# Two weight transposes moved into the free halves of the score banks, and the probabilities' low parts made ahead of the side work's at three tiles

## What was changed

In the loop's rounds, `Wq` (side work of tile 13) and `Wk` (tile 14) are written to banks 4 and 5 of a list of eight, the second banks of `sc0` and `sc1`, instead of the `gp` banks 0 and 1. What was kept for the last round in `free` (a wait for the exponentials up to tile 11 before a score bank is first used) is written for any round. Since `Wq` and `Wk` no longer use banks 0 and 1, `Wv` (bank 0) now follows `FT` there, and `AV11` (bank 1) follows `AV00`. On VectorE, at tiles 13 to 15 of all rounds, `low_p` of tile s - 3 is issued ahead of the low parts of the side work that ended at tile s - 1 (`FT` and `AV00` at 13, `Wq` at 14, `Wk` at 15; in the last round the pieces that stand there). The number and sizes of the computing instructions stay the same.

```diff
-        TILE_BANKS = [0, 1, 0, 1, 0, 1, 0, 1, 1, 0, 0, 1, 0, 1, 0, 1]
+        TILE_BANKS = [0, 1, 0, 1, 0, 1, 0, 1, 1, 0, 0, 1, 4, 5, 0, 1]
 
         LOWS_FIRST = (6, 9)
+        PROBS_FIRST = (13, 14, 15)
...
-            return Round(LAST if isinstance(u, int) else ROUND, banks8 if isinstance(u, int) else banks4, START.n + u * ROUND.n, START.na + u * ROUND.na,
+            return Round(LAST if isinstance(u, int) else ROUND, banks8, START.n + u * ROUND.n, START.na + u * ROUND.na,
                          START.nd + u * ROUND.nd)
...
                     if s >= 1 and s not in SUMS_LAST:
                         recip(u, s - 1)
+                    if s in PROBS_FIRST:
+                        low_p(u, s - LAG)
                     if s >= 1 and s not in LOWS_FIRST:
                         low(finished(s - 1, r), r)
-                    if s >= LAG:
+                    if s >= LAG and s not in PROBS_FIRST:
                         low_p(u, s - LAG)
...
-                    pe.wait_ge(exp_done, 2 * NT * PAIRS - {4: 4, 5: 4, 6: 1, 7: 0}[r.order.bank[name]])
+                    pe.wait_ge(exp_done, 2 * NT * r.u + 2 * NT - {4: 4, 5: 4, 6: 1, 7: 0}[r.order.bank[name]])
...
             def heads(u, r):
-                r.groups = NTG * u
+                r.u, r.groups = u, NTG * u
```

## What the kernel has to compute

```python
x = L0_attn_x                                    # (1, 1024, 256)
xn = _layernorm(x, axis=-1)
k = jnp.einsum('ihd,bpd->biph', W_K, x)          # here x is xn; 16 heads of 128
q = jnp.einsum('ihd,bpd->biph', W_Q, x)
v = jnp.einsum('ihd,bpd->biph', W_V, x)
scores = jnp.einsum('biph,biqh->biqp', k, q)
masked = scores * mask - 1e10 * (1.0 - mask)     # causal
attn = jax.nn.softmax(masked / jnp.sqrt(d_head), axis=-1)
z = jnp.einsum('biqp,biph->biqh', attn, v)
out = jnp.einsum('df,bqf->bqd', W_O, z_flat)
x = x + out + ffn(xn)                            # then the second layer
...
```

## Where the time went without the edit

| what | value |
|---|---|
| time, median of 3 | 721.54 us (721.17 to 722.53) |
| profiled execution, its own time | 723.24 us |
| span of the profiled execution | 721.4 us |
| TensorE matmul busy | 673.1 us (93%) |
| VectorE busy | 525.5 us (73%) |
| ScalarE busy | 379.5 us (53%) |
| GpSimd busy | 197.4 us (27%) |
| chain that ended last | PE 77%, DVE 13%, ACT 4%, issue 3% |

### Profiler output for the unedited kernel

How to read it: one execution, slowest core, us unless ns; L and a number is a source line. 1 busy time by engine, 2 the same in 40 slices (tenths; PEclk the granted TensorE clock), 3 DMA queues, 4 the chain that set the end, 5 groups by cost and what they waited for, 6 DMA issues and landing times.

```text
span 721.4 us, 13881 instructions
## 1 busy us (share of the span) xinstructions
PE 673.1 (93%) x4290; PEld 601.8 (83%) x4290; DVE 525.5 (73%) x1292; ACT 379.5 (53%) x832; POOL 197.4 (27%) x305
## 2 busy tenths in 40 slices
PE   3599999999999999999999999999999878999997
PEld 2488888879888988888788879888988857999997
DVE  5767778667876777676778667876776978776774
ACT  3545646563765466465737563774457654232322
POOL 2323302310331133023202410430134184142313
PEclk9879999999999999999999999999999989999999
DMA  8400200010001001000200020010014109757330
GB/s 290 161 1 16 63 1 0 15 62 0 15 7 55 0 15 38 23 0 15 62 0 0 15 62 0 15 32 1 1 35 120 29 1 194 142 159 135 52 63 20
DMA packets 40254, 34.50 MB, mean 48 GB/s; under 512 B 4994, under 2 KB 39074, under 8 KB 39970
## 3 DMA queue, kind: packets, MB, share of 16 engines
q1 hardware_dynamic: 40226, 34.15, 18.5%
HBM read 24.18 MB, written 9.96 MB: 47 GB/s over the span
## 4 chain that ended last, share of the span: by engine, by line
PE 77%; DVE 13%; ACT 4%; issue 3%; POOL 1%; DMA 0%; DVEq 0%; ACTq 0%
PE gp L1446 12%; PE gp L1448 11%; PE gp L1447 11%; PE tp L1452 8%; PE sc L1496 4%; PE sc L1497 4%; PE sc L1499 4%; PE sc L1783 4%; PE tp L1446 3%; PE tp L1448 2%; PE tp L1447 2%; DVE pT1l L1151 2%; PE tp L1568 2%; PE gp L1452 2%; ACT pT1h L873 1%
## 5 line engine op out<-in xcount | busy, mean ns | idle before, releaser
L701 POOL TENSOR_SCALAR prob<-prob,rinv 128x1024 f32<-128x1024 f32 (+7 forms) x128 | 96.0, 752 | 199.4 <-DVE rinv L1143 199.4
L864 ACT ACTIVATE prob<-sc,nmax 128x1024 f32<-128x1024 f32 (+7 forms) x128 | 95.7, 748 | 91.6 <-DVE nmax L1138 91.6
L1138 DVE CUSTOM_DVE_ANT_1 sc<-sc,mask 128x1024 f32<-128x1024 f32 (+1 forms) x64 | 66.0, 1032 | 37.1 <-PE sc L1499 37.1
L1452 PE MATMUL tp<-ident,prob 128*128 128x128 f32 x576 | 85.0, 275 | 6.1 <-DVE pT1l L1151 4.5
L1452 PEld LDWEIGHTS tp<-ident,prob 128*128 128x128 f32 x576 | 67.4, 140 | 19.2 <-DVE pT1l L1151 10.9
L1151 DVE TENSOR_TENSOR pT1l<-tp,pT1h 128x512 fp32r<-128x512 f32 (+3 forms) x128 | 69.3, 583 | 1.4
L873 ACT ACTIVATE pT1h<-tp 128x512 fp32r<-128x512 f32 (+3 forms) x128 | 59.6, 522 | 19.8 <-PE tp L1452 19.8
L1446 PE MATMUL gp<-pT1h,vh 128*128 128x512 f32 (+2 forms) x128 | 50.1, 391 | 2.6 <-DVE vl L1083 1.9
L1448 PE MATMUL gp<-pT1h,vl 128*128 128x512 f32 (+2 forms) x128 | 46.0, 360 | 0.0
L1447 PE MATMUL gp<-pT1l,vh 128*128 128x512 f32 (+2 forms) x128 | 45.9, 358 | 0.0
L873 ACT ACTIVATE pT0h<-tp 128x512 fp32r<-128x512 f32 (+1 forms) x64 | 26.5, 441 | 36.6 <-PE tp L1452 36.5
(11 more groups left out here) (510 smaller groups left out, 2067.9 us busy)
## 6 DMA issues: line engine op xcount, KB each, us to landing
qk_scratch<-stagh SPq DMA_DIRECT2D x16, 256.0 KB, 3.5
st_q<-qk_scratch SPq DMA_DIRECT2D x16, 192.0 KB, 5.1
st_k<-qk_scratch SPq DMA_DIRECT2D x16, 192.0 KB, 5.8
raw_q<-in_L_attn_W_Q_dram SPq DMA_DIRECT2D x8, 256.0 KB, 2.6
raw_k<-in_L_attn_W_K_dram SPq DMA_DIRECT2D x8, 256.0 KB, 2.8
raw_v<-in_L_attn_W_V_dram SPq DMA_DIRECT2D x8, 256.0 KB, 3.0
raw_q<-in_L_attn_W_O_dram SPq DMA_DIRECT2D x8, 256.0 KB, 2.5
qk_scratch<-stagl SPq DMA_DIRECT2D x8, 256.0 KB, 3.2
```

The source lines that it names most:

```text
L701: nc.gpsimd.tensor_scalar(prob[s % 4][:, 0:w], prob[s % 4][:, 0:w], rinv[:, s % 4:s % 4 + 1], 1.0, ALU.mult, ALU.mult).then_inc(pn_done, 1)
L864: nc.scalar.activation(prob_view(prob[s % 4], TILE[s]), score_view(sc[s % 2], TILE[s]), ACT.Exp, scale=-1.0, bias=nmax[:, s % 4:s % 4 + 1] ...
L1138: nc.vector.tensor_tensor_reduce(score_view(sc[s % 2], i), score_view(sc[s % 2], i), mask_view(i), -1.0, 3e38, ALU.add, ALU.min, nmax[:, s ...
L1452: last = nc.tensor.transpose(g[:, k * P:(k + 1) * P], b, idn)
```

## A guess before measuring

TensorE, busy 93%, was taken to set the end, with two waits a round worth 8 us at most; about 0.8 us left in place of 1.14 saves 7 x 0.34 = 2.4 us, giving 719.1 us, range 716.8 to 721.5.

## Timing with the edit

The edit saved 0.7% of the run time.

| | before | after |
|---|---|---|
| time, median | 721.72 us (721.17 to 722.53, 4 runs) | 716.96 us (715.83 to 717.09, 4 runs) |
| ratio after / before | | 0.993, 95% interval 0.9912 to 0.9947 |
| profiled execution, own time | 723.24 us | 717.07 us |
| its span | 721.4 us | 715.2 us |
| TensorE matmul busy | 673.1 us (93%) | 670.7 us (94%) |

The change takes 4.8 us (0.7%) off. The forecast was 719.1 us: it lies 2.1 us above the measured time, and the gain that it forecast, 2.4 us, is half of the measured one.

A forecast was written before the change was run, and what follows sets the result against it.

The forecast's parts named there:

- What bounds the kernel: Whole span: TensorE sets the end, busy 93%; in a loop round it hardly waits outside two waits, 0.63 and 0.51 us.
- removing the wait ahead of the query weights gains nothing by itself: Loop rounds: the new bank removes the 0.63 us wait, but TensorE comes 0.6 us sooner to tile 12's, where VectorE limits.
- The term for VectorE's order: VectorE, tiles 13 onward: 0.67 us of query weights out of the way less 0.33 us idle, low part 0.34 us sooner.
- the gain of the banks was the visible wait alone: Loop rounds: the new bank removes the query weights' 0.63 us wait for FT's low part; no other bank gain was named.
- the ceiling: Seven loop rounds: all of both TensorE waits, 7 x 1.14 = 8 us, is the most that could be gained.
- the work behind covers the later low parts: Behind the changed stretch: TensorE's three microseconds of attention sums should cover the side work's later low parts.
- The way to slower: Tiles 14 and 15: idle time repeats, row maxima and exponentials slip, TensorE waits 0.3 us more a round, 723.6 us; slower 0.07.

## Looking back

### Why the prediction was wrong in size

The gain was about twice the forecast, mainly because the new bank of the key weights, to which the prediction gave no term, is worth 2.6 us of the 4.6 us.

**What bounds the kernel: right, but with one wait too few.** The prediction said that TensorE sets the end and waits in each loop round at two places of the stretch, for the low part of FT (a feed-forward piece) ahead of the turned query weights, and for a probabilities' low part ahead of tile 12's transposes. TensorE's path through this stretch became 0.63 us shorter and the round 0.66 us, 4.6 us in seven rounds of the measured 4.8 us. But TensorE waited at a third place too, below. The longer wait of 1.05 us, which the prediction put outside the stretch, is that of the same stretch in the last round, ahead of tile 11's transposes. It fell to 0.57 us, and nothing of that is left two pieces on: the transposes behind tile 12's start 5.94 us after tile 10's, where they started after 5.87 us before.

**That removing the wait ahead of the query weights gains nothing by itself, as TensorE only waits later: right in effect, wrong in place.** With only the query weights' transposes moved to another bank and VectorE's old order, the kernel took 721.57 us against 721.60 us. The prediction put the wait that takes over at tile 12's transposes. It is at tile 11's, which wait for tile 10's low part: with both new banks and VectorE's old order they wait 0.96 us, and tile 12's keep the 0.5 us they had.

**The term for VectorE's order, 0.67 us of query weights less 0.33 us of idle time, 0.34 us a round: right.** Tile 12's transposes start 0.29 us sooner (4.35 against 4.64 us after tile 10's), VectorE does idle for 0.34 us at tile 13, and with the order added to the new banks the loop went from 467.4 to 465.4 us, 2.0 us where 2.4 us were forecast. The idle time was not to be saved by undoing the order there: with VectorE's order at tile 13 put back, and tiles 14 and 15 left new, that idle time was gone and a round was 0.29 us longer, as with no new order at all: VectorE then idled 0.63 us at tile 14. Tile 13's order gives tile 10's low part sooner, so tile 11's transposes start 0.48 us sooner, and with them ScalarE's copy of tile 11, for which VectorE otherwise waits. And with tile 13's order alone the kernel took 721.66 us against 721.65 us, for then the query weights' low part, 0.67 us, stands ahead of tile 11's. The new order at some of the tiles is worth nothing or costs time; at all of them it gives 0.29 us a round.

**The step that failed: the gain of the banks was the visible wait alone.** The prediction read two waits with brackets, took their 8 us as the ceiling, and gave the new bank of the key weights no term at all. That bank is over half of the result, 2.6 of 4.6 us, and the main cause of what was missed. Before, the first attention sum of the second head (AV11) used the bank of the key weights' transposes and waited for their low part, ready at 353.42 us. It started at 353.55 us, 0.70 us after the value weights' transposes began; freed, it starts 0.36 us after them. With only the key weights moved to a score bank, and VectorE's order and the other banks as before, the kernel took 718.49 us against 721.60 us (ratio 0.9952, 0.9936 to 0.9969), and its loop was 2.6 us shorter, though the two waits that the prediction read were all there, 4.4 and 4.7 us. The sum is 2.6 us for the bank (from first to last FT 470.0 - 467.4 us, 0.37 us a round) and 2.0 us for the order (467.4 - 465.4 us, 0.29 us a round), 4.6 us.

**Why it did not show in the list of TensorE's waits.** The trace shows the value weights' transposes as busy for 0.60 us, to 353.45 us, but in the kernel after the change the next matmul starts 0.36 us after they began. The record thus covers 0.24 us of a wait behind it, and a longer wait loses part of its length in its bracket: the one of 0.63 us held the query weights' transposes back by 0.80 us (they start 1.45 us after tile 10's before and 0.65 us after them with the change). The brackets of the matmuls in the stretch add up to 0.63 + 0.51 = 1.14 us before and 0.48 + 0.71 = 1.19 us after, and the stretch is 0.63 us shorter.

The rows of the weight loads (PEld) do show it. These are all their brackets in the stretch, before and then after:

```profile
349.17 0.42 PEld L1452 LDWEIGHTS gp<-ident,raw_q 128*128 128x128 f32 x4 [0.87 <-issue]
...
350.29 0.53 PEld L1452 LDWEIGHTS tp<-ident,prob 128*128 128x128 f32 x5 [0.32 <-DVE pT1l L1151]
...
352.36 0.42 PEld L1452 LDWEIGHTS tp<-ident,prob 128*128 128x128 f32 x4 [0.72 <-DVE pT1l L1151]
...
353.54 0.19 PEld L1446 LDWEIGHTS gp<-pT1h,vh 128*128 128x128 f32 x1 [0.33 <-issue]
```

```profile
345.81 0.53 PEld L1455 LDWEIGHTS tp<-ident,prob 128*128 128x128 f32 x5 [0.68 <-DVE pT1l L1152]
...
348.07 0.42 PEld L1455 LDWEIGHTS tp<-ident,prob 128*128 128x128 f32 x4 [0.91 <-DVE pT1l L1152]
```

They add up to 2.24 us before and 1.59 us after, 0.65 us less. The hidden wait is the 0.33 us at 353.54, for which the view names no releaser. It is gone, too, where only the key weights were moved, and still there where only the query weights were. In each of the six other kernels, too, the sum of these brackets differs from that of before by as much as AV11's start does, within 0.04 us.

The page "TensorE: Matmul & The Clock Gate" of the Trainium skill says under "Step-by-step: what each phase is for" that the drain of one matmul overlaps the fill of the next; the trace agrees, with 128x256 matmuls shown as 0.28 us long that start every 0.12 us (the ends of such rows are modelled). The Trainium skill's "Perfetto Trace Analysis" warns in its opening note, on judging how close a kernel is to roofline, that matmul busy time "is a bad metric, because matmuls are pipelined"; here it fell by 2.4 us where the span fell by 6.2 us.

**That the work behind covers the later low parts: right, for the new banks.** The low parts of FT and of the query and key weights come 1.2 to 1.4 us later, and TensorE's list shows no wait for them in the loop. It holds only for those banks: the same order with the old banks took 744.39 us against 721.65 us, since the query weights then wait 2.0 us for FT's low part and AV11 1.3 us for the key weights'.

**The way to slower: it did not come.** The prediction feared that the idle time repeats at tiles 14 and 15 and that row maxima slip. In the loop VectorE idles at tile 13, not at tile 14, and at tile 15 for 0.30 us, where it was 0.26 us before; and the row maximum at tile 14 starts 0.45 us later (3.21 against 2.76 us after tile 10's transposes) without holding TensorE up.

### What to carry to other kernels

To price a bank's move, list for every piece on it who uses that bank next and when its last reader ends, and compare the starts of the matmuls with an undisturbed spacing (0.36 us for four transposes here) rather than trust the idle time of the matmuls: a wait that ends while the record of the work before still runs shows none. Read the brackets of the weight loads beside it. Where one wait is removed, look for the next piece on the same engine that then comes sooner, one tile at a time; twice here the visible wait only changed its name. A new order on VectorE, where each tile passes three engines in turn (TensorE's transposes, ScalarE's copy, VectorE's low part), paid here when each tile in the chain had it, and only when nothing else waited soon for what was put back.

### What the runs showed of the hardware

With the new order on VectorE and the old banks, the longer waits of each round came with a lower granted clock, and the loop grew by more than the waits. TensorE's matmul busy time rose from 673.1 to 681.3 us for the same 4290 matmuls, and the granted clock over the span fell from 0.983 to 0.967; in the four executions of this kernel it was 0.967 to 0.978, and the one with 0.967 was the slowest; in 13 executions of the kernel before, measured beside them, it was 0.980 to 0.988. In the row of slices of the page two slices of the loop (from 224 and from 503 us, each 18.6 us long) stand at 8, where the kernel before has 9 all through it; the levels behind such a mean are 2.4 GHz and 1.2 GHz.

```profile
PE 681.3 (91%) x4290; PEld 609.0 (82%) x4290; DVE 525.6 (70%) x1292; ACT 379.1 (51%) x832; POOL 196.6 (26%) x305
...
PEclk9789999999998999999999999998999989999999
```

The rounds tell the two parts apart. These are four of its seven, from one FT to the next (the number before the last two is the granted clock):

```profile
147.70:217.40 69.70, 65.37 (x412) 57.88 (x411) 49.54 (x122) 38.83 (x84) 15.69 (x22) 1.00 0.06 20
217.40:289.80 72.40, 68.54 (x412) 60.69 (x411) 49.49 (x122) 38.79 (x84) 15.71 (x22) 0.95 0.06 19
...
361.10:430.80 69.70, 65.36 (x412) 57.87 (x411) 49.55 (x122) 38.84 (x84) 15.71 (x22) 1.00 0.07 20
...
500.60:572.90 72.30, 68.47 (x412) 60.70 (x411) 49.50 (x122) 38.78 (x84) 16.62 (x27) 0.95 0.14 34
```

Three rounds at a clock of 1.00 took 69.7 to 69.8 us, 2.6 us more than a round before, as AV11's later start says. The four others, at 0.95 to 0.98, took 70.6 to 72.4 us, together 7.8 us above 69.7 us each; so 18.1 us of the loop's 25.9 us are the waits, and the rest stands in the rounds with the lower clock. That the waits made the clock fall is argued, as no run held the clock, and why it fell in these rounds and not in the others stays open.

The clock at the start of the kernel also moved the profiled executions by 1.3 us against each other before the change acted, a quarter of the whole effect.
